# Sums of magnitudes for the scale of W1, a reordered edge stage, and a third buffer for the expert outputs in a fused GNN and mixture-of-experts kernel

### Which function is being tuned?

```python
def _gnn(x, src, dst):                      # x is layernormed
    agg = segment_sum(x[src], dst, 2500)
    return relu((x + agg) @ W1 + b1) @ W2 + b2

def _ffn(xt):                               # xt is layernormed
    gate = softmax(xt @ Wg); topv, topi = top_k(gate, 2)
    topv = topv / (sum(topv) + 1e-6); scores = scatter(topv, topi)
    out = 0
    for e in range(8):
        out += (gelu(xt @ eW1[e] + eb1[e]) @ eW2[e] + eb2[e]) * scores[:, e]
    return out

x = x + _gnn(layernorm(x), src, dst)
x = x + _ffn(layernorm(x))
```

### What does the change do?

- W1's scale comes from sums of magnitudes in place of the largest: |W1| is written as bf16 by VectorE (two of four parts) and ScalarE (two), a product with the constant 2^-9 sums and spreads it to all partitions, and one operation makes the inverse power of two. The scale itself is turned into a column later.
- W1, W2's gate part, Wg and b2 are laid out with channel p*4+k on partition p, so the loads are one piece per partition; the normalised rows are written in that order by ScalarE. Wg's load stands first in its queue. The loads of gb1 and gb2 stand behind the rows' last one.
- The rows come in six batches, four of them loaded at the start. Edge maxima are spread in float16, less 1250. Edge keys, the comparison and the flag stand earlier in VectorE's order, the transposes of edge rows after tile 4 (before 5), and the first windows after tile 6 (before 7).
- At the end of the second layer five normalisations go from VectorE to ScalarE, the weights' loads and splits are reordered, and the token parts stand ahead of expert 3's split.
- In the expert stage y has three buffers; a scatter-add waits for the block three before, and where the expert changes for the two before. The first block is transposed from the gathered rows without a copy, and one gather pair fewer is issued.

```diff
-PAD = 512
 SCALE = 32768.0
 XB = 3
+YB = 3
+PAD = 2 * YB * 128
 AHEAD = 5
 HALF = T // 4
-BATCHES = ((0, 2), (2, 5), (5, 10), (10, 15), (15, 20))
+BATCHES = ((0, 1), (1, 3), (3, 6), (6, 10), (10, 15), (15, 20))
 ZF = 4
-ROWS_AT, FLAG_AT, ROWS_FIRST = 5, 7, 4
+ROWS_AT, FLAG_AT, ROWS_FIRST = 4, 6, 4
...
+            sp.dma_start(Wg_sb[:], Wg.rearrange("(p k) e -> p k e", k=KC)).then_inc(S["wg_in"], 16)
             for cut in CUTS:
                 sp.dma_start(dst_i[cut], dst.rearrange("(p e) -> p e", p=P)[cut]).then_inc(S["dst_in"], 16)
-            sp.dma_start(Wg_sb[:], Wg.rearrange("(k p) e -> p k e", p=128)).then_inc(S["wg_in"], 16)
...
-            for col, row in ((b1_col, gb1), (b2_col, gb2)):
-                sp.dma_start(col[:], row.rearrange("(k p) -> p k", p=128), allow_slow_non_contiguous=True).then_inc(S["small_in"], 16)
-            sp.dma_start(b2_row[:], gb2.rearrange("(o n) -> o n", o=1).broadcast_to([P, D])).then_inc(S["small_in"], 16)
             sp.wait_ge(S["xn_ready"], HALF)
-            load_rows(sp, 3)
+            load_rows(sp, 4)
...
+            sp.dma_start(b1_col[:], gb1.rearrange("(k p) -> p k", p=128), allow_slow_non_contiguous=True).then_inc(S["small_in"], 16)
+            sp.dma_start(b2_col[:], gb2.rearrange("(p k) -> p k", k=KC)).then_inc(S["small_in"], 16)
+            sp.dma_start(b2_row[:], gb2.rearrange("(o n) -> o n", o=1).broadcast_to([P, D])).then_inc(S["small_in"], 16)
...
-            for e in range(3):
+            for e in range(4):
                 load_expert(e)
             store(G - 2, 3)
             load_residual(G - 1, 3)
             store(G - 1, 0)
-            load_expert(3)
+            load_expert(4)
             for q in (1, 2, 3):
                 store(G - 1, q)
-            load_expert(4)
...
-                if k == 3:
+                if k == YB + 1:
                     sp.wait_ge(S["waits_known"], 1)
-                if k >= 2:
-                    sp.wait_ge(y_out[k % 2], 32 * (k // 2))
-                if k in (1, 2):
-                    sp.wait_ge(y_out[(k - 1) % 2], 32)
-                elif k >= 3:
-                    landed = sp.value_load(landed_i[0:1, k:k + 1], min_val=32, max_val=32 * NB)
-                    sp.wait_ge(y_out[(k - 1) % 2], landed)
+                landed = {back: sp.value_load(landed_i[0:1, back - 1, k:k + 1], min_val=32, max_val=32 * NB)
+                          for back in (1, 2) if k - back >= YB}
+                for back in (1, 2):
+                    if k >= back:
+                        sp.wait_ge(y_out[(k - back) % YB], landed[back] if back in landed else 32)
...
-                if k >= XB:
-                    pool.wait_ge(S["x_now_ready"], k - XB + 1)
+                if k == XB:
+                    pool.wait_ge(S["turned"], 2)
+                elif k > XB:
+                    pool.wait_ge(S["x_now_ready"], k - XB)
...
-                if k + XB + 1 <= NB:
+                if k + XB + 1 < NB:
...
-            act.dma_start(W1_sb[:, :, 0:D], gW1.rearrange("(k p) n -> p k n", p=128)).then_inc(S["w1_in"], 16)
-            for b in range(3):
+            act.dma_start(W1_sb[:, :, 0:D], gW1.rearrange("(p k) n -> p k n", k=KC)).then_inc(S["w1_in"], 16)
+            for b in range(4):
                 load_rows(act, b)
             act.wait_ge(S["tables"], 1)
             act.activation(table_t[:], eps_t[0:1, 0:1], ACT.Sqrt)
+            act.wait_ge(S["w1_in"], 16)
+            for k in range(2, KC):
+                act.activation(W1_abs[:, k], W1_sb[:, k, 0:D], ACT.Abs).then_inc(S["w1_abs_too"], 1)
...
-                act.activation(xn[:, t % 3], x_in[:, t % (2 * HALF)], ACT.Identity, scale=rstd1[:, t:t + 1], bias=shift1[:, t:t + 1])\
-                   .then_inc(S["xn_ready"], 1)
+                act.activation(xn[:, t % 3].rearrange("p (c q) -> p c q", c=KC), x_in[:, t % (2 * HALF)].rearrange("p (q c) -> p c q", c=KC),
+                               ACT.Identity, scale=rstd1[:, t:t + 1], bias=shift1[:, t:t + 1]).then_inc(S["xn_ready"], 1)
...
+            def norm2(g, q):
+                n = 4 * g + q
+                act.wait_ge(S["shift2_ready"], n - T + G + 1)
+                act.activation(xt[:, q], x2[:, q], ACT.Identity, scale=rstd2[:, n:n + 1], bias=ln2[:, q % 2, 9:10]).then_inc(S["xt_ready"], 1)
...
-            split_high(0)
+            split_high_up(0)
             std2(G - 1, 0)
+            norm2(G - 2, 3)
+            split_high_down(0)
+            std2(G - 1, 1)
+            norm2(G - 1, 0)
             split_high_up(1)
-            std2(G - 1, 1)
+            std2(G - 1, 2)
+            norm2(G - 1, 1)
             split_high_down(1)
-            std2(G - 1, 2)
+            norm2(G - 1, 2)
+            std2(G - 1, 3)
             split_high_up(2)
-            std2(G - 1, 3)
+            norm2(G - 1, 3)
             split_high_down(2)
-
-            split_high(3)
-            split_high(4)
 
             act.wait_ge(S["at_tile_ready"], 1)
             act.activation(token_part[:, :, 0], at_tile[:], ACT.Copy, scale=iota_p[:]).then_inc(S["parts_ready"], 1)
+            split_high(3)
             act.wait_ge(S["shifted_ready"], 1)
             act.activation(shifted[:], shifted[:], ACT.Exp)
             act.activation(share[:], share[:], ACT.Exp).then_inc(S["exp_ready"], 1)
             act.activation(table_t[:], eps_t[0:1, 0:1], ACT.Gelu)
+            split_high(4)
...
+                act.wait_ge(S["turned"], 2 * k)
+                if k == NB:
+                    act.sem_inc(S["x_now_ready"], 1)
+                    return
                 act.wait_ge(xg_in[k % XB], 32 * (k // XB + 1))
-                if k >= 1:
-                    act.wait_ge(S["turned"], 2 * k)
                 act.activation(x_now[:], xg[:, k % XB], ACT.Copy).then_inc(S["x_now_ready"], 1)
 
-            take_block(0)
...
-            dve.tensor_reduce(spans[:, 0], dst_v, AX.X, ALU.min)
             step(dve.tensor_reduce(spans[:, 1], dst_v, AX.X, ALU.max))
             dve.wait_ge(S["ident_ready"], 1)
-            dve.tensor_tensor(hit[:, 1].rearrange("p (c q) -> p c q", c=CPP), ident[0:P, 0:P].rearrange("p (o q) -> p o q", o=1).broadcast_to([P, CPP, P]),
-                              spans[:, 1].rearrange("p (c o) -> p c o", o=1).broadcast_to([P, CPP, P]), ALU.mult).then_inc(S["spans_wide"], 1)
+            dve.scalar_tensor_tensor(wide[:].rearrange("p (c q) -> p c q", c=CPP), spans[:, 1].rearrange("p (c o) -> p c o", o=1).broadcast_to([P, CPP, P]),
+                                     -float(MID), ident[0:P, 0:P].rearrange("p (o q) -> p o q", o=1).broadcast_to([P, CPP, P]), ALU.add, ALU.mult)\
+               .then_inc(S["spans_wide"], 1)
 
             dve.wait_ge(S["w1_in"], 16)
-            step(dve.tensor_scalar(W1_size[:].bitcast(I32), W1_sb[:, :, 0:D].bitcast(I32), MAGNITUDE, None, ALU.bitwise_and))
-            step(dve.tensor_tensor(W1_most[:], W1_size[:, 0], W1_size[:, 1], ALU.max))
-            step(dve.tensor_tensor(W1_most[:], W1_most[:], W1_size[:, 2], ALU.max))
-            dve.tensor_tensor(W1_most[:], W1_most[:], W1_size[:, 3], ALU.max).then_inc(S["w1_most_ready"], 1)
+            for k in range(2):
+                dve.scalar_tensor_tensor(W1_abs[:, k], W1_sb[:, k, 0:D], -1.0, W1_sb[:, k, 0:D], ALU.mult, ALU.max).then_inc(S["w1_abs_ready"], 1)
...
-            def weight_scale():
+            def invert_scale():
+                dve.wait_ge(S["w1_summed"], 1)
+                dve.tensor_scalar(w1_inverse[:].bitcast(I32), psum[:, WIN].bitcast(I32), EXPONENT, EXPONENT, ALU.bitwise_xor, ALU.bitwise_and)\
+                   .then_inc(S["w1_inverse_ready"], 1)
+                dve.wait_ge(S["w1_inverse_ready"], 1)
+
+            def scale_weights(k):
+                dve.tensor_tensor(W1_sb[:, k, 0:D], W1_sb[:, k, 0:D], w1_inverse[:], ALU.mult).then_inc(S["w1_scaled"], 1)
+
+            def scale_back():
                 dve.wait_ge(S["w1_turned"], 1)
-                step(dve.tensor_reduce(w1_most[:], psum[:, WIN].rearrange("p (m k) -> p m k", m=KC), AX.X, ALU.max))
-                step(dve.tensor_scalar(w1_most[:], w1_most[:], LEAST, MOST_W, ALU.max, ALU.min))
-                step(dve.tensor_scalar(w1_scale[:].bitcast(I32), w1_most[:].bitcast(I32), EXPONENT, None, ALU.bitwise_and))
-                dve.tensor_scalar(w1_inverse[:].bitcast(I32), w1_scale[:].bitcast(I32), -1, 254 << 23, ALU.mult, ALU.add)\
-                   .then_inc(S["w1_inverse_ready"], 1)
+                dve.tensor_scalar(w1_scale[:].bitcast(I32), psum[:, WIN + 1, NE:NE + KC].bitcast(I32), -1, 254 << 23, ALU.mult, ALU.add)\
+                   .then_inc(S["w1_scale_ready"], 1)
...
-            def scale_weights():
-                dve.wait_ge(S["w1_spread"], 1)
-                for k in range(KC):
-                    ins = dve.tensor_tensor(W1_sb[:, k, 0:D], W1_sb[:, k, 0:D], psum[:, WIN + 1], ALU.mult)
-                ins.then_inc(S["w1_scaled"], 1)
-
-            def find_chunks():
-                dve.wait_ge(S["tables"], 1)
```

(179 more changed lines are left out.)

14 lines of the change are left out of this document (6 added, 8 removed).

### Where does the old version spend its time?

One profiled execution on the slowest core, in us unless ns is written; L12 is line 12 of the kernel. 1 busy time (PEld: TensorE's weight loads), 2 busy tenths in 40 slices (PEclk: granted clock), 3 DMA queues, 4 the chain that ended last, 5 costly groups with the idle time before them and its releaser, 6 DMA issues.

```text
span 659.8 us, 10249 instructions
## 1 busy us (share of the span) xinstructions
PE 565.7 (86%) x3671; PEld 438.5 (66%) x3672; DVE 412.6 (63%) x777; ACT 298.3 (45%) x569; POOL 251.4 (38%) x215
## 2 busy tenths in 40 slices
PE   2598989999999999999999999706999899999900
PEld 1486878756657666666766665705889788889800
DVE  5655866777468769876974321886566575554542
ACT  0264646524242233224222203356676676767662
POOL 4242312303043007003300610206477778787663
PEclk9999989999899999999999999856999999999965
DMA  9361300020021111220211223796588989999894
GB/s 239 71 167 36 118 0 1 6 70 0 2 64 48 49 49 48 62 79 3 81 60 49 62 80 117 260 305 193 117 183 168 190 187 194 187 205 196 176 175 64
DMA packets 41441, 71.87 MB, mean 109 GB/s; under 512 B 11084, under 2 KB 15316, under 8 KB 41000
## 3 DMA queue, kind: packets, MB, share of 16 engines
q0 software_dynamic: 12864, 29.74, 22.8%
q1 hardware_dynamic: 27009, 36.81, 19.4%
q10 hardware_dynamic: 1518, 4.66, 2.5%
HBM read 46.07 MB, written 26.17 MB: 109 GB/s over the span
## 4 chain that ended last, share of the span: by engine, by line
PE 59%; DMA 14%; ACT 7%; DVE 7%; POOL 6%; issue 5%; SPq 1%; ACTq 1%; POOLq 0%; DVEq 0%
PE psum L1302 26%; PE psum L1286 9%; DMA out_x<-y,target_i 7%; PE psum L1222 7%; PE psum L1339 7%; POOL out_x L580 4%; PE psum L1433 3%; DMA Wg_sb<-in_L_ffn_Wg 3%; PE psum L1444 3%; POOL xg L573 2%; DMA x_in<-in_x 2%; DVE stat L817 1%; ACT y L780 1%; ACT h L657 1%; PE psum L1410 1%
## 5 line engine op out<-in xcount | busy, mean ns | idle before, releaser
L965 DVE TENSOR_TENSOR hot_key<-iota_key,key_w 128x1200 f16<-128x1200 f16 x125 | 115.5, 924 | 67.7 <-PE psum L1286 66.9
L639 ACT ACTIVATE counts<-psum 128x400 bf16<-128x400 f32 x125 | 61.6, 507 | 152.2 <-PE psum L1286 151.9
L580 POOL DMA_INDIRECT out_x<-y,target_i x54 | 90.4, 1673 | 37.3 <-ACT y L780 13.4
L1302 PE MATMUL psum<-counts,z_hi 125*128 125x500 bf16 x400 | 102.2, 376 | 2.2 <-ACT h L657 1.6
L1302 PE MATMUL psum<-counts,z_lo 125*128 125x500 bf16 x400 | 101.5, 376 | 0.0
L547 POOL TENSOR_TENSOR h_lo<-h,h_hi 128x500 fp32r<-128x500 f32 x16 | 23.5, 1499 | 167.9 <-ACT h_hi L664 167.9
L965 DVE TENSOR_TENSOR hot_lo<-iota_lo,lo_w 128x768 f16<-128x768 f16 x125 | 83.6, 668 | 0.0
L1286 PE MATMUL psum<-hot_key,hot_lo 128*128 128x200 f16 x750 | 81.8, 249 | 0.7 <-ACT counts L639 0.7
L1286 PEld LDWEIGHTS psum<-hot_key,hot_lo 128*128 128x128 f16 x750 | 66.1, 98 | 21.5 <-ACT counts L639 0.9
L1222 PE MATMUL psum<-W_sb,xT 128*125 128x256 f32 (+1 forms) x320 | 76.1, 392 | 0.0
L573 POOL DMA_INDIRECT xg<-xt_d,token_i x56 | 58.4, 1042 | 39.7 <-DVE token_i L1122 23.0
(11 more groups left out here) (229 smaller groups left out, 1062.0 us busy)
## 6 DMA issues: line engine op xcount, KB each, us to landing
w_raw<-in_L_ffn_W SPq DMA_DIRECT2D x16, 512.0 KB, 6.3
b_now<-in_L_ffn_b SPq DMA_DIRECT2D x27, 256.0 KB
x_res<-in_x SPq DMA_DIRECT2D x20, 224.0 KB
out_x<-x SPq DMA_DIRECT2D x20, 224.0 KB
xt_d<-xt SPq DMA_DIRECT2D x20, 224.0 KB
x_in<-in_x SPq DMA_DIRECT2D x2, 1120.0 KB
x_in<-in_x ACTq DMA_DIRECT2D x1, 1120.0 KB
W_sb<-in_L_gnn_W ACTq DMA_DIRECT2D x1, 1024.0 KB, 8.0
```

What stands on the lines that cost most here:

```text
L580: pool.indirect_dma_start(out=out[:, :], in_=y[:, k % 2, i], in_offset=None, out_offset=bass.IndirectOffsetOnAxis(ap=target_i[:, 2 * k + i ...
L639: act.activation(counts[:, it % 2, :, place:place + W], psum[:, WIN + w % 2, 0:MW].rearrange("p (w h) -> p h w", w=W), ACT.Copy).then_inc( ...
L965: ins = dve.tensor_tensor(hot[:, w % RING].rearrange("p s (n two) -> p s n two", two=2), iota[:].rearrange("p (o n two) -> p o n two", o=1 ...
L1302: ins = mm(psum[:, AGG + c, 0:GN], half[:, t, c * 128:(c + 1) * 128], counts[0:P, g % 2, t], start=(t == 0 and n == 0), stop=(t == T - 1 a ...
```

### How fast was the old version?

| what | value |
|---|---|
| time, median of 3 | 665.39 us (665.36 to 666.18) |
| profiled execution: time, span | 661.56 us, 659.8 us |
| busy: PE, DVE, ACT, POOL | 565.7, 412.6, 298.3, 251.4 us |
| mean granted clock of TensorE | 0.95 of full speed |
| first read of W1 by VectorE (L798) | at 9.50 us |
| wait of TensorE before the edge rows are transposed (L1238) | 3.07 us, until 56.40 us |
| scatter-add issue on POOL (L580) | 54 times, 1673 ns each |
| gather issue on POOL (L573) | 56 times, 1042 ns each |

### Faster or slower?

Run time went down by 1.4%.

The changed kernel takes 655.42 us (655.22 to 655.69, four runs) against 665.38 (663.23 to 666.18): ratio (new time over old) 0.9856, 95% interval 0.9832 to 0.9879, or 10 us where 19 were forecast. The profiled executions took 661.56 and 655.69 us, spans 659.8 and 654.0: that execution of the kernel before was quicker than its four timed ones, so the two traces stand for 5.8 of the 10 us.

What follows compares the result with a forecast made beforehand. The prediction took TensorE to be held at the start by two late preparations, and later by weight, copy and block waits. Gains of 7, 4 and 8 us sum to 19, from 665.4 to 646 us, range 637 to 655.

Steps and rivals of the forecast that it cites:

- the front: Start through first layer: earlier gate weights and W1 scaling bring the first product 8.5 us earlier, of which 7 us count.
- the part from the end of the second layer on: Behind the second layer 4 us from waits and a copy removed, and 8 us in the expert stage.
- at about 18: First layer's start: first product at about 18 us instead of 26.52, by adding durations of like instructions from W1's landing.
- the flag of the edge check: First layer: TensorE already waits 3.07 us for this flag, so not all of the 8.5 us passes.
- The token parts and the first block: Behind the second layer: ScalarE's 6.45 us stand for expert 3's weights and a 1.06 us copy leave the path; 4 us.
- The expert stage: Blocks from the first scatter-add to the span's end: third y buffer and shorter empty blocks together count 8 us.
- with a third y buffer at most 6.7 us come back: Expert blocks, first to 24th scatter-add: 7.03 us a block against 6.74 undisturbed, so at most 6.7 us return.
- TensorE's undisturbed 6.74: Expert stage: undisturbed blocks take 6.74 us, against 7.03 us a block from first to 24th scatter-add.
- The end, part of that 8: Three empty blocks to the span's end: 27.6 us become 24, four pairs of adds at 3.9 and one landing.
- The rival, a lower granted clock in the expert stage: Denser expert stage lowers TensorE's clock for a quarter of its blocks, 40 us at double time: about 686 us; slower 0.05.

### Why was the prediction right in sign and wrong in size?

Forecast were 646 us (637 to 655), 19 us less than before; measured were 655.4, 10 less. The sign held; the front, forecast at 7 us, gave nothing, and the part from the end of the second layer on, forecast at 12, gave 9. That later part is the main cause of the measured 10 us: put alone into the kernel before, it brings 661.0 to 651.8 us, ratio 0.9851, where the whole change has 0.9856.

- *The front, forecast at 7 us.* The preparations went as forecast: the gate weights are there at 2.70 us instead of 19.44, W1 is scaled at 16.95. The step that failed is the first product of the first layer, put "at about 18" and measured at 24.78 us (26.52 before): the sum followed W1, the one operand, and left out the order in which the other operand, the transposed rows, is made. Already in the kernel before the two ended together, W1's scaling at 26.23 us and the copy of the transposed rows at 26.46. The rows' batches were cut to one, two, three and four tiles, so the first tile's product stood on TensorE behind the second tile's transposes, and with it behind another batch's statistics and the edge keys.
- *What held the front back.* An early first product was not worth 7 us either. As what would hold part of the gain back the forecast named the flag of the edge check; that wait of TensorE shrank from 3.07 to 0.36 us, and others came in its place: with tile 0's product issued before tile 1's transposes the first product came at 18.75 us, but the last one at 127.60, as without it, and the time stayed (654.1 us). VectorE had the statistics of tiles 6 to 9 and of tiles 10 to 14 behind the edge comparison and the taking of edge rows, and ScalarE waits for a batch's roots (its standard deviations) before it normalises earlier tiles. With these statistics moved ahead, and the first product freed, the last product of the first layer came 13 us earlier and the kernel took 642.4 us, 11.8 less than the changed kernel on the same chip. So a gain of the size forecast for the front could be had, and the order of the change held it back: the earlier kernel had the statistics of tiles 5 to 9 as one batch ahead of the edge comparison, the change put those of tiles 6 to 9 behind it. Those of tiles 10 to 14 stood behind it before as well; how much of the 11.8 us the same order would have given the earlier kernel is open.
- *The token parts and the first block, forecast at 4 us.* Right in kind: from the last product of the first layer to the first scatter-add the trace shortened by 5.8 us. ScalarE no longer stands for expert 3's weights, and the transposes wait for no copy. By the trace 3.9 of the 5.8 us are won up to the first product with the token parts, 0.7 more up to the first block's transposes and 1.2 more up to the first add; which edit gives which was not run.
- *The expert stage, forecast at 8 us, 6.7 of them at most within the blocks.* The term of the sum that fell is "with a third y buffer at most 6.7 us come back": from the first add to the 24th pair the trace shortened by 2.0 us (161.8 to 159.8), and only at its end, where the gather pair left out lets the 24th pair follow after 3.8 us instead of 6.4; up to the 23rd pair it took 155.3 us before and 156.0 after. The 7.1 us a block are GpSimd's issues (two adds and two gathers, 6.5 us together) and the waits for landed adds, at the first blocks and where the expert changes: 11.4 us in all before, 11.7 after, with one more such wait of 1.2 us at block 3. The forecast had the 6.5 us in hand and still took TensorE's undisturbed 6.74 as the pace to return to, and the third buffer for what would bring it. Between these waits the blocks mostly follow each other at 6.4 to 6.9 us, little more than GpSimd's own issues, so a wait is not made up, whatever the buffers.
- *The end, part of that 8.* Forecast was that from the 24th pair on 27.6 us become 24; measured were 26.9 in the first trace of the changed kernel and 25.5 in a second. From the 23rd pair it went from 34.0 to 30.7. With two y buffers in the changed kernel that stretch stayed at 33.9 us, and the time was 658.3 us, only 2.7 less than the kernel before on that chip; two kernels with three, altered otherwise only in the place of the first product or in the channel order, took 654.1 and 653.8 there. So 4 to 7 us of the gain hang on the third buffer. The empty blocks, which need no new expert, are where it is worth something: the gather pair left out brings the 24th pair forward with two buffers as well, but the wait then comes back one block later.
- *The rival, a lower granted clock in the expert stage*, did not come: from 460 to 545 us the granted clock is 1.00 of full speed after the change (0.99 before), from 545 to 630 us 0.95 (1.00 before), a stretch in which TensorE was busy for 72.4 us instead of 79.2, having done more before it (84.7 us against 81.1).

### What carries over to other kernels?

When a preparation is shortened, follow the other operand of the first product that waits for it, in the order of each engine's queue, tile by tile: an engine that serves several streams in order passes a wait of one stream on to all. Cutting the first batch smaller makes the second batch's statistics the next wait; they belong ahead of side work, however early that work has been moved. An added buffer pays only where the buffer is the last wait: count what the issuing engine and the ordering waits leave free before taking the gaps back.

### What did the runs show of the hardware?

Reading every fourth float32 along a row costs ScalarE 1.31 us for 125x512 elements against 0.81 for the same elements read in order (with the channel order of before put back). The Trainium skill, "SBUF — State Buffer", section "Door 1: The DMA port swizzle", says that SBUF has lines of 16 bytes and that an access which crosses to a new line pays a penalty; four float32 are such a line, and the trace agrees in kind.

A wait can cost TensorE twice. Granted clock (the column PEclk, share of full speed; before it the busy time of PE, PEld, DVE, ACT and POOL, behind it the busy share of the DMA engines and GB/s) in stretches of the changed kernel around its wait at 43.30 us, and of the kernel with VectorE's statistics moved ahead of the edge work:

```profile
40.00:44.00 4.00, 0.70 (x5) 0.64 (x6) 2.04 (x9) 2.23 (x4) 0.64 (x1) 1.00 0.32 123
44.00:47.00 3.00, 3.00 (x10) 2.42 (x10) 0.56 (x4) 2.52 (x5) 1.15 (x1) 0.62 0.97 272
47.00:50.00 3.00, 3.00 (x15) 2.45 (x14) 0.00 (x0) 0.73 (x3) 0.00 (x0) 0.81 0.62 157
```

```profile
35.00:40.00 5.00, 5.00 (x27) 4.30 (x27) 4.45 (x6) 3.98 (x9) 1.22 (x3) 1.00 0.99 254
40.00:44.00 4.00, 3.64 (x22) 2.93 (x21) 1.00 (x5) 2.98 (x6) 1.22 (x2) 1.00 0.43 104
44.00:47.00 3.00, 3.00 (x18) 2.67 (x18) 2.29 (x4) 1.54 (x2) 1.07 (x1) 1.00 0.00 0
```

After TensorE's 3.72 us without work the granted clock falls to 0.62 over 44 to 47 us, that is in part to 1.2 of 2.4 GHz, and the tile's sixteen products take 5.45 us against 3.67; without the wait the clock stays at 1.00, also from 35 to 40 us, where the DMA engines are as busy (0.99) as behind the wait (0.97). Not every wait lowers the clock so: after 2.64 us without work it is 0.74 from 65.80 to 71.20 us in the changed kernel, and the sixteen products take 4.63 us; after the same 2.64 us in the kernel that issues tile 0's product before tile 1's transposes it is 1.00 from 67.20 to 71.50, and they take 3.76. Nor does the shown clock explain every long product: the first tile's sixteen take 5.11 us at 24.78, where the profile has 1.00. The Trainium skill, "TensorE: Matmul & The Clock Gate", section "What's actually happening", says that the throttled clock is the default and activity releases it; the trace agrees: 0.62 behind the wait, 1.00 where the work goes on.
